# Attention kernel with split operands: the high parts become 16-bit floats

## The edit

The high parts of all split operands (four weights, x, the attention output) are 16-bit floats (F16) instead of float32r. The second and third pass use these high parts, so the separate 16-bit copies and the instructions that made them are gone. The keys of even tiles go through their passes in the same order as the others. The last four tiles read ln_g and ln_b from two PSUM banks, in which ScalarE copies them after the last use of the banks; GpSimd's square roots of these tiles share one semaphore.

```diff
-        wk_hi, wk_lo, wk_16 = sb("wk_hi", [P, EC, E], F32R), sb("wk_lo", [P, EC, E], F16), sb("wk_16", [P, EC, E], F16)
+        wk_hi, wk_lo = sb("wk_hi", [P, EC, E], F16), sb("wk_lo", [P, EC, E], F16)
...
-        xT_hi = [sb(f"xT_hi{i}", [P, EC, P], F32R) for i in range(2)]
+        xT_hi = [sb(f"xT_hi{i}", [P, EC, P], F16) for i in range(2)]
         xT_lo = [sb(f"xT_lo{i}", [P, EC, P], F16) for i in range(2)]
-        xT_16 = [sb(f"xT_16{i}", [P, EC, P], F16) for i in range(2)]
...
             def x_low(t):
-                pool.wait_ge(xhi_done, 2 * (t + 1))
+                pool.wait_ge(xhi_done, t + 1)
                 nc.gpsimd.tensor_tensor(xT_lo[t % 2][:, :, :], x_t[t // 2 % 2][:, t % 2, :, :],
-                                        xT_hi[t % 2][:, :, :].bitcast(F32), ALU.subtract).then_inc(xlo_done, 1)
+                                        xT_hi[t % 2][:, :, :], ALU.subtract).then_inc(xlo_done, 1)
-
-            def half(k, i, w_16):
-                pool.wait_ge(w_scaled, 2 * order.index(k) + 1)
-                nc.gpsimd.tensor_scalar(w_16[:, halves[i], :], raw[k][:, halves[i], :], scale_of(k), 1.0, ALU.mult, ALU.mult
-                                        ).then_inc(w_half, 1)
...
             def end_z_lean(t):
                 i = t - END
                 dve.wait_ge(end_aggr[i], 2)
-                nc.vector.scalar_tensor_tensor(end_z_of[i], x1_of(t), end_mv["B"][:, i, 0:1], g_row[:, :],
+                dve.wait_ge(gb_put, 1)
+                nc.vector.scalar_tensor_tensor(end_z_of[i], x1_of(t), end_mv["B"][:, i, 0:1], ps_o[:, 0, :],
                                                ALU.subtract, ALU.mult).then_inc(end_g[i], 1)
...
-            def x_half(t):
-                v, j = t // 2, t % 2
-                nc.scalar.activation(xT_16[t % 2][:, :, :], x_t[v % 2][:, j, :, :], ACT.Copy).then_inc(xhi_done, 1)
...
             def o_high(t):
                 act.wait_ge(o_ready, mixed_by(t))
                 nc.scalar.activation(o_turned(t)[0][:, :, :].rearrange("p a (r n) -> p r a n", r=2),
-                                     mixed_in(t).rearrange("p r (a n) -> p r a n", a=EC), ACT.Copy
-                                     ).then_inc(ohi_done, 1)
-                nc.scalar.activation(o_turned(t)[2][:, :, :].rearrange("p a (r n) -> p r a n", r=2),
                                      mixed_in(t).rearrange("p r (a n) -> p r a n", a=EC), ACT.Copy
                                      ).then_inc(ohi_done, 1)
...
             o_high(NT - 1)
+            act.wait_ge(olo_done, NT - 1)
+            nc.scalar.copy(ps_o[:, 0, :], g_row[:, :]).then_inc(gb_put, 1)
+            nc.scalar.copy(ps_o[:, 1, :], b_row[:, :]).then_inc(gb_put, 1)
             x1_scaled(NV - 3)
...
-                if t >= 4 and t % 2 == 0 and k == "k":
-                    for e in range(EC):
-                        nc.tensor.matmul(ps, x_16[:, e, :], w_lo[:, e, :], start=e == 0, stop=False)
-                    for e in range(EC):
-                        nc.tensor.matmul(ps, x_hi[:, e, :], w_hi[:, e, :], start=False, stop=False)
-                    for e in range(EC):
-                        mm = nc.tensor.matmul(ps, x_lo[:, e, :], w_16[:, e, :], start=False, stop=e == EC - 1)
-                    mm.then_inc(ready, 1)
-                    return
                 for e in range(EC):
...
                     nc.tensor.matmul(ps, x_hi[:, e, :], w_hi[:, e, :], start=e == 0, stop=False)
...
-                    nc.tensor.matmul(ps, x_16[:, e, :], w_lo[:, e, :], start=False, stop=False)
+                    nc.tensor.matmul(ps, x_hi[:, e, :], w_lo[:, e, :], start=False, stop=False)
...
-                    mm = nc.tensor.matmul(ps, x_lo[:, e, :], w_16[:, e, :], start=False, stop=e == EC - 1)
+                    mm = nc.tensor.matmul(ps, x_lo[:, e, :], w_hi[:, e, :], start=False, stop=e == EC - 1)
                 mm.then_inc(ready, 1)
...
             values(0)
-            spare(7)
+            spare(14)
             values(1)
```

More of the change, by code:

```diff
@@ L6 @@
 F32 = mybir.dt.float32
-F32R = mybir.dt.float32r
 F16 = mybir.dt.float16
@@ L43, in bank @@
             return ctx.enter_context(nc.psum_tensor(name, [P, E], F32))
-        wk_hi, wk_lo, wk_16 = sb("wk_hi", [P, EC, E], F32R), sb("wk_lo", [P, EC, E], F16), sb("wk_16", [P, EC, E], F16)
-        wq_hi, wq_lo, wq_16 = sb("wq_hi", [P, EC, E], F32R), sb("wq_lo", [P, EC, E], F16), sb("wq_16", [P, EC, E], F16)
-        wv_hi, wv_lo, wv_16 = sb("wv_hi", [P, EC, E], F32R), sb("wv_lo", [P, EC, E], F16), sb("wv_16", [P, EC, E], F16)
-        wo_hi, wo_lo, wo_16 = sb("wo_hi", [P, EC, E], F32R), sb("wo_lo", [P, EC, E], F16), sb("wo_16", [P, EC, E], F16)
+        wk_hi, wk_lo = sb("wk_hi", [P, EC, E], F16), sb("wk_lo", [P, EC, E], F16)
+        wq_hi, wq_lo = sb("wq_hi", [P, EC, E], F16), sb("wq_lo", [P, EC, E], F16)
+        wv_hi, wv_lo = sb("wv_hi", [P, EC, E], F16), sb("wv_lo", [P, EC, E], F16)
+        wo_hi, wo_lo = sb("wo_hi", [P, EC, E], F16), sb("wo_lo", [P, EC, E], F16)
         bo_row = sb("bo_row", [P, E])
@@ L84, in fused @@
         inv = [sb(f"inv{i}", [P, 16, 2]) for i in range(2)]
-        oT_hi = [sb(f"oT_hi{i}", [P, EC, P], F32R) for i in range(2)]
+        oT_hi = [sb(f"oT_hi{i}", [P, EC, P], F16) for i in range(2)]
         oT_lo = [sb(f"oT_lo{i}", [P, EC, P], F16) for i in range(2)]
-        oT_16 = [sb(f"oT_16{i}", [P, EC, P], F16) for i in range(2)]
         res = sb("res", [P, 2, 2, E])
@@ L123, in fused @@
         w_cast = sem("w_cast")
-        w_half, wv_half = sem("w_half"), sem("wv_half")
         w_split = sem("w_split")
@@ L145, in fused @@
         rows_put = sem("rows_put")
+        gb_put = sem("gb_put")
         first_centred = sem("first_centred")
@@ L185, in fused @@
         end_aggr = [sem(f"end_aggr{i}") for i in range(4)]
-        end_var = [sem(f"end_var{i}") for i in range(4)]
+        end_var = sem("end_var")
         end_root = [sem(f"end_root{i}") for i in range(4)]
@@ L211, in back_of @@
             return w_back[:, n:n + 1].bitcast(F32)
-        halved = {("k", 0): 1, ("k", 1): 2, ("q", 0): 3, ("q", 1): 4, ("v", 0): 5, ("o", 0): 6, ("o", 1): 7}
         def total_of(k):
@@ L253, in o_turned @@
         def o_turned(t):
-            return (xT_hi[0], xT_lo[0], xT_16[0]) if t == END + 1 else (oT_hi[t % 2], oT_lo[t % 2], oT_16[t % 2])
+            return (xT_hi[0], xT_lo[0]) if t == END + 1 else (oT_hi[t % 2], oT_lo[t % 2])
         def mixed_by(t):
@@ L355, in _ @@
             sp.wait_ge(w_split, 2)
-            sp.wait_ge(w_half, halved["k", 1])
             load_half("o", wo, 0)
@@ L376, in _ @@
             sp.wait_ge(w_split, 4)
-            sp.wait_ge(w_half, halved["q", 1])
             for p in range(2, NV - 1):
@@ L491, in z_scale @@
                 nc.gpsimd.tensor_tensor(z[:, v % 2, j, :], z[:, v % 2, j, :], g_row[:, :], ALU.mult).then_inc(zg_done, 1)
+            roots = ["A0", "A1", "B0", "B1", "A2", "C1", "A3", "C0", "B2", "B3", "C2", "C3"]
             def end_root_of(k, t, scale=1.0, eps=EPS):
@@ L495, in end_root_of @@
                 pool.wait_ge(end_aggr[i], n)
-                nc.gpsimd.tensor_scalar(end_ve[k][:, i:i + 1], end_mv[k][:, i, 1:2], scale, eps, ALU.mult, ALU.add).then_inc(end_var[i], 1)
-                pool.wait_ge(end_var[i], n)
+                nc.gpsimd.tensor_scalar(end_ve[k][:, i:i + 1], end_mv[k][:, i, 1:2], scale, eps, ALU.mult, ALU.add).then_inc(end_var, 1)
+                pool.wait_ge(end_var, roots.index(f"{k}{i}") + 1)
                 nc.gpsimd.tensor_tensor(end_rs[k][:, i:i + 1], end_ve[k][:, i:i + 1], minus_half[:, 0:1], ALU.pow).then_inc(end_root[i], 1)
@@ L544, in _ @@
             nc.gpsimd.memset(p_bd[:, :, :, :], 0.0).then_inc(p_zeroed, 1)
-            half("k", 0, wk_16)
-            half("k", 1, wk_16)
             x_low(1)
             x_root(1)
-            half("q", 0, wq_16)
-            half("q", 1, wq_16)
-            half("v", 0, wv_16)
             x_centre(2)
@@ L558, in _ @@
             x_low(3)
-            half("o", 0, wo_16)
             normalise(0)
             normalise(1)
-            half("o", 1, wo_16)
             x_centre(4)
@@ L717, in low @@
                 nc.vector.scalar_tensor_tensor(lo[:, halves[i], :], raw[k][:, halves[i], :], scale_of(k),
-                                               hi[:, halves[i], :].bitcast(F32), ALU.mult, ALU.subtract).then_inc(w_split, 1)
+                                               hi[:, halves[i], :], ALU.mult, ALU.subtract).then_inc(w_split, 1)
             def k_turn(t):
@@ L781, in o_low @@
             def o_low(t):
-                dve.wait_ge(ohi_done, 2 * mixed_by(t))
+                dve.wait_ge(ohi_done, mixed_by(t))
                 nc.vector.tensor_tensor(o_turned(t)[1][:, :, :].rearrange("p a (r n) -> p r a n", r=2),
                                         mixed_in(t).rearrange("p r (a n) -> p r a n", a=EC),
-                                        o_turned(t)[0][:, :, :].rearrange("p a (r n) -> p r a n", r=2).bitcast(F32),
```

(56 more changed lines are left out.)

## What the kernel has to compute

```python
def proj(W, b):
    y = jnp.einsum('nse,fe->nsf', x, W) + b
    return y.reshape(n, s, h, d).transpose(0, 2, 1, 3)
Q = proj(Wq, bq)
K = proj(Wk, bk)
V = proj(Wv, bv)
scores = jnp.einsum('nqhd,nkhd->nhqk', Q, K) * scale
attn = jax.nn.softmax(scores, axis=-1)
out = jnp.einsum('nhql,nlhd->nqhd', attn, V)
out = out.reshape(n, s, e)
return jnp.einsum('nse,fe->nsf', out, Wo) + bo
...
x = x + _layernorm(_L0_attn_ref(_layernorm(x, axis=-1), ...), axis=-1)
x = x + _layernorm(_L0_ffn_ref(_layernorm(x, axis=-1), ..., L0_ffn_ln_g, L0_ffn_ln_b), axis=-1)
```

## Where the time went without the edit

| | before |
|---|---|
| median of 3 runs | 1613.5 us (1612.9 to 1613.6) |
| the profiled execution | 1612.61 us, its span 1610.9 us |
| TensorE matmul busy | 1569.2 us, 97% of the span |
| TensorE weight load busy | 916.7 us, 57% |
| VectorE busy | 1353.4 us, 84% |
| ScalarE busy | 962.2 us, 60% |
| GpSimd busy | 1388.8 us, 86% |
| chain that ended last | TensorE 93%, GpSimd 3% |

### Its profile

The page is one execution under the profiler, slowest core; times in us unless marked ns, Lnnn a source line. Parts: engine busy times, 40 slices in busy tenths (PEclk is TensorE's granted clock), DMA queues, the critical chain, the costliest instruction groups (busy, mean ns, idle before and its releaser), DMA issues.

```text
span 1610.9 us, 59515 instructions
## 1 busy us (share of the span) xinstructions
PE 1569.2 (97%) x22566; PEld 916.7 (57%) x22566; DVE 1353.4 (84%) x2476; ACT 962.2 (60%) x2009; POOL 1388.8 (86%) x1429
## 2 busy tenths in 40 slices
PE   7999999999999999999999999999999999999992
PEld 3555555555555555555555555555555555555551
DVE  7778888888888888888888888888888888888887
ACT  5455565565565565565565565565665665665654
POOL 4768988988988988988988988988988988988968
PEclk9999999999999999999999999999999999999997
DMA  6765766766766766766766766766766766766652
GB/s 229 191 169 156 211 169 182 209 167 185 207 165 189 206 164 186 208 162 190 207 161 193 205 166 191 205 162 194 204 160 198 202 160 200 202 156 203 162 147 75
DMA packets 388653, 293.72 MB, mean 182 GB/s; under 512 B 296854, under 2 KB 296854, under 8 KB 388380
## 3 DMA queue, kind: packets, MB, share of 16 engines
q1 hardware_dynamic: 345936, 223.54, 52.1%
q10 hardware_dynamic: 42444, 66.37, 13.2%
HBM read 155.46 MB, written 67.24 MB: 138 GB/s over the span
## 4 chain that ended last, share of the span: by engine, by line
PE 93%; POOL 3%; DVE 1%; ACT 1%; issue 1%; DMA 0%; ACTq 0%; POOLq 0%; DVEq 0%
PE ps_q L1339 7%; PE ps_v L1339 7%; PE ps_y L1440 7%; PE ps_q L1345 7%; PE ps_v L1345 7%; PE ps_q L1356 7%; PE ps_y L1442 7%; PE ps_v L1356 7%; PE ps_y L1445 6%; PE ps_s L1395 6%; PE ps_o L1417 5%; PE ps_k L1329 4%; PE ps_k L1339 4%; PE ps_k L1331 4%; PE ps_k L1345 3%; PE ps_k L1333 3%
## 5 line engine op out<-in xcount | busy, mean ns | idle before, releaser
L1120 ACT ACTIVATE q_sb<-ps_q,qk_back 128x512 f32<-128x512 f32 x127 | 87.5, 689 | 357.8 <-PE ps_q L1356 356.4
L486 POOL TENSOR_TENSOR o_sb<-o_sb,x 128x512 f32<-128x512 f32 x122 | 153.7, 1279 | 95.2 <-ACT o_sb L1071 95.0
L451 POOL TENSOR_TENSOR x_t<-x_t,mr_row 128x512 f32<-128x512 f32 x126 | 195.0, 1548 | 10.4 <-DMA mr_row<-x_d 8.2
L458 POOL TENSOR_TENSOR x_t<-x_t,mr_row 128x512 f32<-128x512 f32 x126 | 197.9, 1570 | 0.5
L742 DVE SCALAR_TENSOR_TENSOR x<-ps_y,y_back,bo_row 128x512 f32<-128x512 f32 x125 | 93.8, 751 | 98.3 <-PE ps_y L1445 98.2
L464 POOL TENSOR_TENSOR xT_lo<-x_t,xT_hi 128x512 f16<-128x512 f32 x127 | 163.5, 1287 | 5.9 <-ACT xT L1088 5.8
L1339 PE MATMUL ps_q<-wq_hi,xT_hi 128*128 128x512 f32 x508 | 162.0, 440 | 1.6 <-issue 1.6
L474 POOL TENSOR_TENSOR x<-x,res 128x512 f32<-128x512 f32 x124 | 160.8, 1297 | 2.1 <-ACT x L1071 2.1
L1339 PE MATMUL ps_v<-wv_hi,xT_hi 128*128 128x512 f32 x508 | 162.6, 441 | 0.0
L731 DVE STREAM_TRANSPOSE qT<-q_sb 128x512 f32<-128x512 f32 x128 | 134.5, 1051 | 32.2 <-ACT q_sb L1120 32.2
L1440 PE MATMUL ps_y<-wo_hi,oT_hi 128*128 128x512 f32 x500 | 160.1, 441 | 0.0
(11 more groups left out here) (221 smaller groups left out, 3649.9 us busy)
## 6 DMA issues: line engine op xcount, KB each, us to landing
x_in<-in_xa SPq DMA_DIRECT2D x64, 512.0 KB, 6.5
x_t<-in_xt SPq DMA_DIRECT2D x64, 512.0 KB, 8.5
k_bd<-kT SPq DMA_DIRECT2D x512, 64.0 KB, 3.3
v_d<-v_tok ACTq DMA_DIRECT2D x128, 256.0 KB, 2.5
v_key<-v_d SPq DMA_DIRECT2D x128, 256.0 KB, 4.4
res<-in_xr SPq DMA_DIRECT2D x64, 512.0 KB, 5.6
p_bd<-pT ACTq DMA_DIRECT2D x500, 64.0 KB, 2.7
out<-o_sb SPq DMA_DIRECT2D x62, 512.0 KB, 7.4
```

Source lines behind the costliest of these rows:

```text
L451: nc.gpsimd.tensor_tensor(x_t[v % 2][:, j, :, :], x_t[v % 2][:, j, :, :], mr_row[v % 2][:, :, 0, j].unsqueeze(1).to_broadcast([P, EC, P]), ...
L458: nc.gpsimd.tensor_tensor(x_t[v % 2][:, j, :, :], x_t[v % 2][:, j, :, :], mr_row[v % 2][:, :, 1, j].unsqueeze(1).to_broadcast([P, EC, P]), ...
L486: nc.gpsimd.tensor_tensor(o_sb[:, v % 2, j, :], o_sb[:, v % 2, j, :], x1[:, v % 3, j, :], ALU.add).then_inc(out_done, 1)
```

## Measured

Run time went down by 2.8%.

| | before | after |
|---|---|---|
| median (4 runs each, side by side) | 1613.2 us (1612.4 to 1613.6) | 1568.35 us (1567.3 to 1568.7) |
| the profiled execution | 1612.61 us, span 1610.9 us | 1568.02 us, span 1566.3 us |
| TensorE matmul busy | 1569.2 us, 97% | 1527.8 us, 98% |
| TensorE weight load busy | 916.7 us, 57% | 772.0 us, 49% |
| VectorE busy | 1353.4 us, 84% | 1371.4 us, 88% |

After over before is 0.9717, with a 95% interval of 0.9705 to 0.973: 44.85 us less.

A forecast was written before the change was run, and what follows sets the result against it. The prediction took TensorE to bound the kernel in the loop, with a chain of waits from matmul to matmul. From 1613.5 us it took 50 for the loop and 3 for start and end: 1560 us, between 1552 and 1578.

The forecast's parts named there:

- TensorE bounds the loop: In the loop from 400 to 1200 us, TensorE is busy for all 800.00 us and bounds the kernel.
- the other engines can follow: In the loop, a turn falls by about 3.4%; GpSimd, 89% busy, still fits, with less room.
- the clock stays: In the loop, the forecast time rests on the granted clock staying at 1.00.
- The strongest way to the other side: In the loop, denser 16-bit work or new pauses lower the clock to 0.95: about 1636 us; chance of slower 0.03.
- the slower load of a 32-bit stationary operand: In the loop's high by high passes, loads of 189 ns against 98 were taken as the reason for 0.93 us.
- The loop's gain: Over 61 turns of the loop, 0.82 us saved in each: 50 us.
- The term of the keys of even tiles: In each loop turn, the even keys' passes of 0.97 and 0.94 us fall to 0.86, saving about 0.19 us.
- Start and end: Outside the loop, fewer 16-bit copies on ScalarE and weight copies on GpSimd save 2 to 4 us in all.
- the reading of ln_g and ln_b in PSUM: For the last four tiles, it needs two new copies on ScalarE and was counted as even.

## Looking back

### Why the prediction held, and where a step failed

The prediction was 1560 us, between 1552 and 1578, and faster; measured were 1568.35 us.

The main cause is the operand type of the matmuls that multiply high part by high part: 16-bit floats instead of float32r, a 32-bit type, in a loop that TensorE bounds. With nothing changed but this type the kernel went from 1613.39 to 1574.39 us, 39.0 of the 44.85 us, and its loop took 1442.5 us, as short as with the whole change (1441.8). A pass, four such matmuls with 512 columns, takes 0.93 us in float32r and 0.86 us in 16-bit floats. TensorE stays busy for 799.96 of 800 us in the loop, so each shorter pass shortens the kernel.

That TensorE bounds the loop, that the other engines can follow, and that the clock stays: right. Between 400 and 1200 us GpSimd went from 711.90 to 720.00 us of work and VectorE from 679.87 to 712.03, TensorE waited for 0.04 us, and the granted clock read 1.00 before and after. The strongest way to the other side, a clock lowered by denser work, didn't happen.

That the slower load of a 32-bit stationary operand, 189 ns against 98, is the reason of the slower pass: wrong. This is the step that failed. With half of the stationary columns left out of these loads, and so half of the output rows without this part, a load fell to 135 ns; the pass kept its 0.93 us, and the kernel took 1612.3 us against 1613.39. With each high by high matmul cut in two of 256 columns, which doubles the number of loads, the float32r pass took 0.94 us, and 0.87 us with 16-bit operands. Within a pass the float32r matmuls start 0.23 to 0.24 us apart and the 16-bit ones 0.22, so it is no cost paid once in a pass either. The difference of 0.07 us per pass follows the columns streamed: float32r streams them about 8% more slowly (0.93 / 0.86). The forecast survived the wrong reason because it took the difference from the chain and not from the loads. Had it been priced by the loads (4 x 91 ns a pass), it would have been far too large. Whether the moving operand's 4 bytes per element or the arithmetic of the type sets the pace stays open: operands of both kinds in one matmul weren't run.

The Trainium skill bears on this step in two places, on its page "TensorE: Matmul & The Clock Gate". Under "Step-by-step: what each phase is for" it says that the next stationary operand loads while the present matmul runs; the trace agrees, since a load of 189 ns is hidden. Under "Back-to-back issue gap" it estimates the gap of one matmul at the full clock as N / 2.4 + 2.5 ns, 215.8 ns for 512 columns, and says that this is too much for a stream of loads and matmuls, for which it has about 131 ns. The measured gaps decide: the 16-bit passes, such a stream, take 0.86 us for four, 215 ns each, and so agree with the first figure and not with the second; the float32r ones, at 0.93 / 4 = 0.2325 us, agree with neither.

The loop's gain, forecast as 50 us, was 37.8. The term of the keys of even tiles was mis-sized. I let their first pass fall from 0.97 to 0.86 us; it stayed at 0.97. It had 16-bit operands before the change already, and it pays for its place behind the small matmuls of the attention. That is 0.11 us in each of 61 turns, 6.7 us. The second turn of the changed kernel's loop took 25.89 us instead of about 23.6, 2.3 us once: TensorE stood still in it twice for 0.95 us, the first time for the transfer that brings the keys. The rest, about 3 us, lies in durations that the chain shows to 0.01 us only and in turns of which most took up to 0.1 us more than the shortest.

Start and end, forecast as 2 to 4 us in all, gave 6.8. The start gave 3.2 us: 0.9 came with the type alone, while with the copies gone as well, and ln_g and ln_b in SBUF, the start was 2.7 us shorter than before. What differs between that kernel and the changed one lies at the end, so I take 0.5 us of the start for spread between executions. The end gave 3.6 us. I had counted the reading of ln_g and ln_b in PSUM as even; putting it back to SBUF made the end 3.1 us longer (67.31 to 70.37 us), and the kernel took 1571.49 us. There, an addition with both operands in SBUF holds VectorE for 1.63 us while GpSimd's own addition takes 1.70; with one operand in PSUM they take 0.69 and 1.26. That too much at the loop and too little at both ends partly cancelled is luck: 53 us forecast in all, 44.85 measured.

### What to carry to other kernels

Price a matmul's type by the pace of its passes in the chain of waits, not by its own mean duration or its weight load: 60 ns of difference in the means (440 against 380) were 17 ns on the path, and 91 ns of difference in the loads were none. Before you let a slow entry fall with the type, look whether the same place is slow for another reason; the neighbour ahead of it may be the cause. Where VectorE and GpSimd both read two SBUF operands at the same time, try one of VectorE's in a free PSUM bank: here, at the end of the kernel, it sped up both.

### What the runs showed of the hardware beyond that

VectorE and GpSimd hold each other up when both read two operands in SBUF: 1.63 us against 0.69 for the same VectorE addition, which with both operands in SBUF ended 0.55 us after GpSimd's addition beside it. The Trainium skill, on the page "SBUF — State Buffer" under "SBUF: two separate sides", says that a VectorE operation with two SBUF inputs and a GpSimd operation that reads SBUF exclude each other for a whole instruction. The trace agrees for VectorE's addition, and for GpSimd's, which went from 1.26 to 1.70 us: it began while VectorE's multiplication ahead, also with two SBUF operands, was still running (0.77 us).

More TensorE instructions cost far more than their work. With every high by high matmul cut in two, the 16-bit pass took 0.87 us instead of 0.86, and the kernel, in the one run made, 1743.38 us instead of 1568.35. Between 400 and 1200 us TensorE stood still for 53.6 us in 25 pauses of up to 2.9 us, all before the same small matmuls, and for 4.0 us in 7 pauses within the keys, with no releaser in the profile; the granted clock of the stretch read 0.97. The DMA packets of the trace show what these pauses have in common. A queue that the profile calls "instruction" (q8) brought 208 packets of 16 KB, against 192 in the changed kernel, and each of the 32 pauses ends 1.2 to 1.8 us after such a packet has ended; a moment chosen at random does so about one time in ten. The pause from 846.20 to 848.92 belongs to a packet from 846.21 to 847.19. The same cut with float32r has 32 such pauses, at the same distance. That points to TensorE waiting for its own instructions; no run tests it.
